# Moving the first expert group's row work into the last attention segment, and the last feed-forward's row steps behind a pair of expert products

## The edit

Four things are moved; no operation is added or taken away.

- VectorE adds the first group's rows and takes their moments at step 4 of the last segment (was step 7), and normalises them at step 7 (was the step behind the last).
- GpSimd's part for that group is done one tile earlier.
- So that the rows are there, the load of the first image's stored rows is issued ahead of the wait for the last own products and of the loads of the expert weights.
- In `FINISH`, tails 2, 3 and 4 (the last feed-forward's transposed rows and both halves of its first product) come behind add 0, gelu 3, down 2, up 4 and add 1 of the first group; before, tail 2 stood ahead of add 0 and tails 3 and 4 just behind it.

```diff
--- before.py
+++ after.py
@@ -953,8 +953,8 @@
 
         FINISH = [("channels", 0), ("up", 0, 0), ("up", 0, 1), ("logits", 0), ("gelu", 0, 0), ("gelu", 0, 1),
                   ("down", 0, 0), ("up", 0, 2), ("tail", 0), ("route", 0), ("tail", 1), ("share", 0), ("down", 0, 1), ("gelu", 0, 2),
-                  ("norm_ffn",), ("bias", 0), ("up", 0, 3), ("tail", 2), ("add", 0, 0), ("tail", 3), ("tail", 4), ("gelu", 0, 3),
-                  ("down", 0, 2), ("up", 0, 4), ("add", 0, 1), ("leaky",), ("down", 0, 3), ("up", 0, 5), ("gelu", 0, 4),
+                  ("norm_ffn",), ("bias", 0), ("up", 0, 3), ("add", 0, 0), ("gelu", 0, 3),
+                  ("down", 0, 2), ("up", 0, 4), ("add", 0, 1), ("tail", 2), ("tail", 3), ("tail", 4), ("leaky",), ("down", 0, 3), ("up", 0, 5), ("gelu", 0, 4),
                   ("add", 0, 2), ("rows", 1), ("add", 0, 3), ("tail", 5), ("gelu", 0, 5), ("norm", 1), ("down", 0, 4), ("up", 0, 6),
                   ("down", 0, 5), ("up", 0, 7), ("add", 0, 4), ("channels", 1), ("gelu", 0, 6), ("logits", 1),
                   ("add", 0, 5), ("gelu", 0, 7), ("down", 0, 6), ("up", 1, 0), ("route", 1), ("gelu", 1, 0), ("down", 0, 7),
@@ -1050,16 +1050,16 @@
                         if k % GROUPS == 1 and 1 <= k // GROUPS < LAYERS - 1:
                             next_weights(k // GROUPS - 1)
 
-                    sp.wait_ge(own_ready, OWN_STEPS * SEGS)
-                    sp.dma_start(mw1, moe_w1.rearrange("e d f -> d e f")).then_inc(experts_loaded, 16)
-                    sp.dma_start(mw2, moe_w2.rearrange("e f d -> f e d")).then_inc(experts_loaded, 16)
-
                     sp.wait_ge(x1_spilled, 16 * IMAGES)
                     for b in range(IMAGES):
                         sp.wait_ge(kdot_ready, UNITS - PER * (IMAGES - 1 - b))
                         if b:
                             sp.wait_ge(x1_back, 16 * b)
                         sp.dma_start(x2[:, T * b:T * (b + 1)], x1_store[b]).then_inc(x1_back, 16)
+                        if b == 0:
+                            sp.wait_ge(own_ready, OWN_STEPS * SEGS)
+                            sp.dma_start(mw1, moe_w1.rearrange("e d f -> d e f")).then_inc(experts_loaded, 16)
+                            sp.dma_start(mw2, moe_w2.rearrange("e f d -> f e d")).then_inc(experts_loaded, 16)
                     sp.wait_ge(experts_loaded, 32)
                     sp.wait_ge(x1_back, 16 * IMAGES)
                     for m in range(GROUPS):
@@ -1709,7 +1709,7 @@
                             own_block_total(seg)
                         gate(tile)
                         weights(tile)
-                        if tile == TILES - 2:
+                        if tile == TILES - 3:
                             row_norm(0)
                         terms_of(tile)
                         if r == 1:
@@ -2026,9 +2026,9 @@
                             tile = (s - 2) // CH
                             hide_first(tile)
                             selection_max(tile)
+                        if s == UNITS - 4:
+                            expert_rows(0)
                         if s == UNITS - 1:
-                            expert_rows(0)
-                        if s == UNITS:
 
                             evacuated(dve, ("e", UNITS - 2, G - 1))
                             expert_norm(0)
```

## The computation

```python
x = x + conv_attention(group_norm(x))
t = to_tokens(x)                                  # 1024 x 128
t = t + L1(layer_norm(t))                         # below
t = t + moe(layer_norm(t))                        # below
# L1, for l in range(2):
    for j in range(2):
        x = x + nsa(layernorm(x), ...)            # compressed, selected and window attention
    h = layernorm(x) @ W1 + b1
    x = x + where(h > 0, h, 0.01 * h) @ W2 + b2
# moe:
    probs = softmax(tokens @ router_w.T); rw, re = top_k(probs, 2); rw = rw / rw.sum(-1)
    out = tokens
    for e in range(8):
        h = gelu(tokens @ w1[e] + b1[e])
        out = out + combine[:, e:e+1] * (h @ w2[e] + b2[e])
```

## Baseline

| | |
|---|---|
| time, median of 3 runs | 1142.87 us (1142.7 to 1147.39) |
| the profiled execution | 1142.75 us; span of its slowest core, 7: 1141.0 us |
| spans of the other cores | 1133.5 to 1139.0 us |
| mean granted TensorE clock of the cores | 0.970 to 0.980 |
| busy on core 7 | PE 1056.0 us (93%), DVE 875.0 (77%), ACT 757.1 (66%), POOL 681.2 (60%) |
| chain that ended last, by engine | PE 41%, DVE 29%, ACT 15%, POOL 8%, issue 7% |

### Profiler output for the unedited kernel

The page is one execution under the profiler, slowest core; times in us unless marked ns, Lnnn a source line. Parts: engine busy times, 40 slices in busy tenths (PEclk is TensorE's granted clock), DMA queues, the critical chain, the costliest instruction groups (busy, mean ns, idle before and its releaser), DMA issues.

```text
span 1141.0 us, 22781 instructions; the slowest of 8 cores (1133.5 to 1141.0 us)
## 1 busy us (share of the span) xinstructions
PE 1056.0 (93%) x7524; PEld 732.4 (64%) x7524; DVE 875.0 (77%) x1801; ACT 757.1 (66%) x2365; POOL 681.2 (60%) x1072
## 2 busy tenths in 40 slices
PE   5988899999999999889998999999999998997898
PEld 2665566766776676666766676577657765665566
DVE  4353878788878887778687887797879786888686
ACT  2345687868686878577766787777777776772243
POOL 2112667586758684958586758684858576765210
PEclk9988999999999999999998999999999998997899
DMA  4000000000000000000000000000000000011000
GB/s 127 1 19 28 1 10 2 11 1 11 1 11 1 29 1 11 1 11 2 11 1 9 22 4 7 9 3 6 5 11 1 7 5 3 9 36 40 1 19 20
DMA packets 8034, 14.53 MB, mean 13 GB/s; under 512 B 1208, under 2 KB 3968, under 8 KB 7792
## 3 DMA queue, kind: packets, MB, share of 16 engines
q1 hardware_dynamic: 7920, 13.08, 3.6%
HBM read 6.80 MB, written 2.10 MB: 8 GB/s over the span
## 4 chain that ended last, share of the span: by engine, by line
PE 41%; DVE 29%; ACT 15%; POOL 8%; issue 7%; DMA 1%; SPq 0%; DVEq 0%; POOLq 0%; ACTq 0%
ACT e_tok L1136 7%; PE ps L1365 6%; DVE neg_max L1777 5%; PE ps L1326 4%; PE ps L1397 4%; DVE hot L1786 3%; DVE prod L1794 3%; DVE lg L1800 3%; PE ps L1490 2%; PE ps L1477 2%; POOL own_prod L1517 2%; ACT v_sel L1197 2%; DVE kv_part L1026 2%; DVE o_tok L1849 2%; PE ps L1412 2%
## 5 line engine op out<-in xcount | busy, mean ns | idle before, releaser
L1136 ACT ACTIVATE e_tok<-ps,neg_max 128x128 f32<-128x128 f32 (+1 forms) x384 | 156.6, 422 | 102.9 <-DVE neg_max L1777 102.8
L1365 PE MATMUL ps<-kv_part,hot 128*128 128x256 f32 x1152 | 188.4, 306 | 0.0
L1365 PEld LDWEIGHTS ps<-kv_part,hot 128*128 128x128 f32 x1152 | 155.2, 190 | 18.2 <-issue 10.4
L1326 PE MATMUL ps<-k_mean,big_a 32*128 32x256 f32 (+1 forms) x1024 | 153.8, 376 | 4.0 <-ACT e_tok L1136 3.4
L1794 DVE TENSOR_TENSOR prod<-ps,qs 128x512 f32<-128x512 f32 x128 | 87.7, 685 | 82.0 <-ACT v_sel L1197 81.4
L999 POOL TENSOR_TENSOR terms<-v_sel,pt 128x512 f32<-128x512 f32 x126 | 146.2, 1220 | 4.9
L1849 DVE TENSOR_REDUCE o_tok<-terms 128x256 f32<-128x1792 f32 (+1 forms) x64 | 141.3, 2208 | 0.4 <-POOL terms L1553 0.4
L1786 DVE TENSOR_SCALAR hot<-e_blk,e_top 128x512 bf16<-128x512 f32 x192 | 100.9, 534 | 37.3 <-ACT e_blk L1073 34.9
L1073 ACT ACTIVATE e_blk<-ps 128x512 f32<-128x512 f32 x192 | 116.3, 633 | 18.1 <-PE ps L1397 17.1
L1397 PE MATMUL ps<-const,e_tok 128*128 128x128 f32 x768 | 124.0, 284 | 2.1 <-ACT pv_t L1073 1.4
L1326 PEld LDWEIGHTS ps<-k_mean,big_a 32*128 32x128 f32 x1024 | 77.2, 184 | 53.3 <-issue 41.0
(11 more groups left out here) (241 smaller groups left out, 2314.1 us busy)
## 6 DMA issues: line engine op xcount, KB each, us to landing
kv_prev<-kv SPq DMA_DIRECT2D x16, 254.0 KB
w<-nsa_w SPq DMA_DIRECT2D x1, 1050.0 KB
w<-nsa_w SPq DMA_DIRECT2D x2, 525.0 KB, 3.6
kv<-x SPq DMA_DIRECT2D x2, 512.0 KB, 6.4
x_store<-v_sel SPq DMA_DIRECT2D x2, 512.0 KB, 2.6
own_prod<-moe_w SPq DMA_DIRECT2D x2, 512.0 KB, 4.7
qs<-x_store SPq DMA_DIRECT2D x2, 512.0 KB, 4.7
out<-kv SPq DMA_DIRECT2D x4, 256.0 KB, 2.0
```

The lines of the kernel that those rows point to most:

```text
L1136: nc.scalar.activation(e_tok[:, s % 2, h, 0:n], score(s, h), ACT.Exp, bias=max_of(s)[:, h:h + 1], accum_out=sums[:, t, 0, a * HC + h:a * H ...
L1326: last = nc.tensor.matmul(score(u, h), qT[rows, a, t * P:(t + 1) * P], k_mean[rows, seg // G % 2, a, 0:n], start=pair == 0, stop=False)
L1365: last = nc.tensor.matmul(dst, one, kv_part[:, c, part, a * HC + h, :], start=(c == 0 and part == 0), stop=(c == g and part == PARTS - 1))
```

## On the chip

Faster: a run takes 0.76% less time than it did.

The changed kernel took 1136.02 us (median; 1144.46 us for the kernel before beside it); the ratio is 0.9924, with a 95% interval of 0.9902 to 0.9947. It is faster by 0.76% of the time before, 8.7 us, with an interval of 6.1 to 11.2 us. In some executions of either kernel the cores of a die were granted a lower clock (in one of the changed kernel's, of 1185.96 us, four cores had 0.91 to 0.92), and the ratio leaves these out.

A forecast was written before the change was run, and what follows sets the result against it. TensorE, in order and nearly always busy to the end, was taken to set the end. Gains of 2.3, 1.7 and 2.5 us less 0.5 us make 6.0 us, so 1136.9 us, range 1133.5 to 1141.0.

The forecast's parts named there:

- first term: End of the last segment: normalisation out from behind the last selection scores, rows out from in front; gain 2.3 us.
- The rows' part: In step 7 the last scores come 1 to 1.5 us later, everything behind them some 2.3 us earlier; gain 2.3 us.
- GpSimd's wait of 8.9 us for the first group's moments: End of the last segment: GpSimd has stood 8.9 us for the first group's moments and no longer waits.
- Not all of TensorE's 5.2 us wait comes back: Before the first group's transposes: ScalarE evacuates them only after the last exponential, which waits for the last selection scores.
- The clock: Last feed-forward: with the gap mostly filled, the clock should not fall from 1.00 to 0.53; gain 2.5 us.
- The pair in the gap: Last feed-forward: one down and one up product run in TensorE's 3.3 us wait for the normalised rows; gain 1.7 us.
- The rows in step 4: VectorE's step 4 lengthens by 1.7 us; it waits there for others, but part may reach TensorE: 0.5 us back.
- The way to end slower: Steps 4 and 7 pass 1.7 and 1.5 us on to TensorE, whose clock drops some 3 us: 1145 us; slower 0.06.

## Review

### Why the prediction was right, and which of its steps were not

The forecast was 6.0 us off the time before, to 1136.9 us; the time was 1136.02 us. That the two times lie 0.9 us apart is partly luck: the gain was 8.7 us by the ratio, and its first term was right for another reason than the one given. Measured from the end of the last attention step on each core, the end of the kernel came 7.3 us earlier (106.85 to 99.52 us, medians over the cores). The causes were separated by kernels that had only some of them: moving the first group's rows and normalisation into the last segment (the rows' part) brings 3.2 us, the clock of TensorE that no longer falls in the last feed-forward 2.8 us, and the pair of expert products that runs in that feed-forward's gap 1.3 us.

**The rows' part: 2.3 us forecast, 3.2 measured, and for the most part by another way.** The forecast took the normalisation at its old price, 2.88 us, and reasoned only on its place: moved ahead of the last selection scores, it should make them 1 to 1.5 us later and all behind them earlier. The scores did not come later at all: the last maximum (L1822) started 2.11 us behind the last gather before and after. The step that failed is the price. Normalisation and addition took 2.57 us in the new place and not 3.6; the moved rows had freed 1.7 us of it, and the rest went into the 0.90 us that VectorE had stood idle there for ScalarE.

The normalisation took 2.88 us because GpSimd was at work: one of its four instructions took 1.62 us, nearly exactly as long as the GpSimd product that had started 0.04 us ahead of it (1.58 us), and the one before that 0.63 us. With the rows and moments made early but the normalisation left in its old place, it took 1.11 us, and the first expert product started 2.2 us earlier, of 3.0 us with the whole rows' part. With that kernel's GpSimd product done twice, so that one runs beside the normalisation again, it took 2.50 us and the gain was gone (end 106.66 us). What put the product there was GpSimd's own part of the rows' work: 0.73 us of waiting for the moments and 1.3 us of work stood ahead of its products of that tile, which started at 1034.85 us before and at 1032.68 us after (last gather at 1034.16 and 1034.29 us). Two us later, they fell right into the normalisation. The place of the normalisation itself, the part that the forecast built on, is the remaining 0.7 us at the first expert product, and 1.1 us at the last feed-forward's transposes.

These 3 us reach the end over VectorE. TensorE starts the transposes of the last attention output 17.8 us behind the gather before and 14.8 us after, on all cores now with a wait for VectorE (0.59 us on core 7; before, six of eight cores had none). Its first four expert matmuls, 3.75 us before with the clock down behind the wait of 5.2 us and 2.90 us after, end sooner than they have to. That wait is a new risk: with the rows' part but the old order of the feed-forward it was 2.23 us on one core of eight, the clock fell in it, the projection took 3.76 us instead of 2.02, and that core ended 2.6 us later than the others. The changed kernel has a wait of 2.22 us on its core 0, and there the clock stayed at 1.00; what decides between the two was not tested.

The Trainium skill's page "SBUF — State Buffer", section "Who interferes with whom", says that VectorE's `tensor_scalar` in a two-port mode and a GpSimd instruction hold the port pair that they share one at a time, whoever starts first, for the whole instruction. This case's traces agree with that rule, with 1.62 us beside 1.58 us for the one that came second, and 0.25 to 0.38 us for each of the four when GpSimd made no long product. That the instruction ran in such a mode is not shown by a trace.

**GpSimd's wait of 8.9 us for the first group's moments: misread.** The profile's row sums two waits, 9.6 us; the long one belongs to the second group, behind the steps, and the first group's was 0.73 us. The forecast took no time from it for the sum, so the sum did not suffer, but the reading hid what the wait was for.

**Not all of TensorE's 5.2 us wait comes back: right, but by another wait.** TensorE transposes the normalised rows right behind the gather now, but then stands 3.7 us for ScalarE's evacuation, which is behind the last exponential. The forecast had the exponential wait for the last scores. These were done at 1036.62 us on core 7; GpSimd subtracts their maximum (L1587) only at 1037.20 us, behind its products. Timelines of GpSimd, ScalarE and TensorE, after:

```profile
1036.62 0.65 POOL L1553 TENSOR_TENSOR terms<-pv_out,inverse 128x256 f32<-128x256 f32 x1
1037.20 0.29 POOL L1587 TENSOR_TENSOR ls<-lg,smax 128x64 f32<-128x64 f32 x1
...
1037.52 0.26 ACT L1182 ACTIVATE ex<-ls 128x64 f32<-128x64 f32 x1 [2.60 <-POOL ls L1587]
1037.69 0.58 ACT L1213 ACTIVATE hT<-ps 128x512 f32<-128x512 f32 x1
...
1038.41 2.90 PE L1477 MATMUL ps<-hT,own_prod 128*128 128x512 f32 x4 [3.69 <-ACT hT L1213]
```

The chain that ended last runs over the same products, from there to VectorE's sum for the attention output:

```profile
1032.68 2.58 POOL terms L999 x2
1035.26 1.45 POOL terms L1562
1036.71 0.58 POOL terms L1553
1037.28 0.02 issue
1037.31 2.29 DVE o_tok L1849
```

**The clock: 2.5 us forecast, 2.8 measured.** Before, TensorE was busy for 3.66 of 7 us with its wait of 3.3 us at the end of that stretch, and the granted clock was 1.00 there and 0.53 in the 6 us behind it, which is nearly all of that time at the lower of its two levels (1.2 instead of 2.4 GHz); four matmuls that take 1.96 us at full speed took 3.75 us. With the rows' part alone the gap stayed 3.34 us and the clock fell as before. With 12 idle products in that gap, and the order of the work otherwise unchanged, it stayed at 1.00 and the end came 2.8 us earlier than with the rows' part alone. The Trainium skill's page "TensorE: Matmul & The Clock Gate", section "What's actually happening", says that the gate goes by how busy TensorE has been recently and passes full or half rate. These runs agree: idle work was enough, 1.95 us for the four matmuls instead of 3.75.

**The pair in the gap: 1.7 us forecast, 1.3 measured.** In the changed kernel it fits into the gap without moving the transposes (they start 25.5 us behind the last gather with and without it), and the down product waits for VectorE's additions first (1.06 us). That it does so is not certain: with the new order of the feed-forward alone the clock fell behind this wait on two of eight cores, the pair took 3.5 us instead of 2.0, and these cores ended 1.2 us later than the others. Against a kernel in which the clock held without the pair, 1.7 us were gained at the feed-forward's second product (32.37 to 30.68 us), and 1.3 us at the end. On one core of each, 1.34 us are left at the second group's transposes (37.68 and 36.34 us), so most of the 0.4 us goes in the products just behind; by which wait stays open.

**The rows in step 4: 0.5 us back forecast, some 0.2 us measured.** From the maximum just ahead of the moved rows (L1822) to the end of the last gather it is 24.8 us before on six cores of eight and 25.2 us on two, and 25.1 us on all eight after. These 0.2 us lie ahead of the gather, and so are not in the 7.3 us. The rest went into waits. On core 7 VectorE's next step started 1.7 us later (1011.15 us instead of 1009.47) and its products 1.2 us later (1015.94 instead of 1014.70). The reciprocal behind them waits for GpSimd's sums anyway; its idle time shrank from 2.71 to 1.57 us and it started at 1018.91 instead of 1018.83 us. Likewise GpSimd's row work, 1.3 us in the tile before, went into its waits for VectorE: the one ahead of L1587, 0.97 us, is gone.

**The way to end slower** needed 1.7 us in step 4 and 1.5 us in step 7 to reach TensorE in full and its clock to fall for it. Of the first 0.2 us reached it, of the second nothing; the clock fell for another wait, and only in kernels with a part of the change, as said above.

The measured gain, 8.7 us by the ratio (6.1 to 11.2), holds the 7.3 us that the traces show behind the steps; the forecast 6.0 us is just below its lower edge. What of the 8.7 us is beyond 7.3 us would have to lie in the steps, whose last gather ends between 1026 and 1035 us from core to core in both kernels; whether any of it does stays open.

### What to carry to other kernels

A group's mean time in a profile is a price under its neighbours: before an instruction is moved, compare its shortest and longest case, and see what GpSimd ran beside the longest. Here small work of an engine off the chain still mattered, because what stands behind it started later and then fell on something that was on the chain. TensorE's gap of 3.3 us cost twice, once as idle time and again as half speed behind it; moving ready work into it gained both (1.3 and 2.8 us), and idle products gained the second. Look at every core: a clock that falls on one of eight is not in a median, and the slowest core sets the time.

### What was not expected of the hardware

- VectorE's `tensor_scalar` of 128x128 f32 took 0.25 to 0.38 us with no long GpSimd product beside it, and 1.62 us when a GpSimd product of 1.58 us had started 0.04 us ahead of it; with the product repeated on purpose it was 1.45 us. GpSimd's product was not lengthened (1.58 us beside the normalisation, 1.56 to 1.58 us away from it).
- The addition of two f32 operands behind it (128x512, L1932) took 0.69 us before and 1.52 us after, where it started 0.08 us behind the first of GpSimd's two products L999, and that one took 1.16 us. So the changed kernel pays a little of the same price in another place; the two products took 2.58 us together, against 2.11 us before, and they lie on its chain. On core 3 GpSimd reached the step ahead of the last exponential (L1587) 2.91 us behind the gather after, and 2.46 us with the normalisation left late.
- TensorE's clock stayed at 1.00 over gaps of 1.06 and 0.29 us with a pair of products between them on all eight cores of the changed kernel, and over a stretch filled with idle products with 0.68 us left open; it fell on all eight cores of the kernel before, with gaps of 3.34 to 3.36 us. Shorter waits ended either way: one of 1.06 us ahead of the pair was followed by half speed on two of eight cores of the kernel with the new order of the feed-forward alone, and one of 2.2 us for the attention output on one core with the rows' part alone, but not on core 0 of the changed kernel.
